# The update gate's input part in the coarse sweeps: written into PSUM by ScalarE for the odd chunks, added by TensorE for the even ones

## The chip, the cores and the metric

The kernel runs on the eight cores of one Trainium2 chip. Four batch rows are computed by cores 0, 2, 4 and 6; the other four cores run the same program on zeros. The metric is the device time of the slowest core in microseconds (us).

## The reference

For each of four batch rows (512 steps of 512 features) a short attention over summed blocks of `x` gives one vector, which is added to every step and normalized; that result is added to `x`. Then a GRU runs over the 512 steps, and its states are added once more:

```python
gi = x @ W_ih + b_ih
gh = h @ W_hh + b_hh
r = jax.nn.sigmoid(i_r + h_r)
z = jax.nn.sigmoid(i_z + h_z)
n = jnp.tanh(i_n + r * h_n)
h_new = (1.0 - z) * n + z * h
```

## The kernel before, in words

The GRU isn't run step by step. The kernel sweeps over the whole sequence: a sweep takes the states of the sweep before, computes all gates for all steps with matrix products, and then runs only the linear recurrence h = z h + (1 - z) n, which one scan of VectorE does for 256 steps. There are twelve sweeps: INPUT, five coarse ones, MID, four fine ones and FINAL. A sweep has eight items. An item is one half of the sequence (`seg`, 256 steps) and one chunk of 128 features (`chunk`); `ORDER` names the eight in turn, and in it chunks 0, 1, 0, 1, 2, 3, 2, 3 follow each other, so that items with an even number have an even chunk and items with an odd number an odd one. Items are numbered through the sweeps: INPUT has 0 to 7, the coarse sweeps 8 to 47, MID 48 to 55, then come the fine ones.

One coarse item i goes through the engines like this:

- TensorE (`products`): one product with the identity adds the stored input part `gi16` of the reset gate into the bank `p_rn`, one that of the update gate into the bank `p_z` (L786). Then there are twelve products of `whh16` with the states (L804), four chunks h in turn, each with one product for r, n and z. Before the products of chunk h it waits for that chunk's scan (`h_ready`). With `BEHIND = 3` the last chunk of an even item needs the scan of item i-3, that of an odd item the scan of item i-4.
- ScalarE: sigmoid of r (L391, `wk_sb<-p_rn`), tanh of the item before (L422, `x_sb<-p_rn`), sigmoid of -z (L403, `wo_sb<-p_z`) and of z, in place in PSUM (L404, `p_z<-p_z`).
- VectorE: (products + bias) * r (L593), plus the input part of n (L602, this feeds the tanh), and after the addend has come the scan (L624, `h<-p_z,h,add`). For the last coarse sweep there is one more operation per item, a scaled copy of the new states in fp16 (L633, `x1T<-h`, `small_states`).
- GpSimd: the addend (1 - z) n (L306, `add<-wo_sb,x_sb`), after the tanh.

The order on each engine is fixed when the program is built: `steps` gives each kind of operation a lag for the coarse, MID, fine and other sweeps, and sorts item number plus lag. Queues are in order, so an instruction that waits holds back all that stand behind it. There are three banks `p_rn` (`RN_BANKS`) and five banks `p_z` (`Z_BANKS`): item i may use its `p_z` bank once the scan of item i-5 has read it. In the fine sweeps and FINAL ScalarE copies the update gate's kept part into `p_z` ahead of the products (`seed`, L416), and TensorE waits for the count `seeded`.

Of the kernel before, what the change touches and what calls it, by code (L numbers as in the profile page):

```python
# [32 lines left out]
N_COARSE = 5  # L33
# [4 lines left out]
Z_BANKS = 5  # L38
# [4 lines left out]
GATE_R, GATE_Z, GATE_N, GATES = 0, 1, 2, 3  # L43
# [4 lines left out]
def cond_resid_gru(nc, x, h0, q, rms_w, wkT, woT, ln_g, ln_b, w_ih, w_hh, b_ih, b_hh, out):  # L48
# [5 lines left out]
    ITEMS = SEGS * C  # L54
# [5 lines left out]
    with ExitStack() as ctx:  # L60
# [28 lines left out]
        ident16 = sb("ident16", [P, P], F16)  # L89
# [92 lines left out]
        def kind(i):  # L182
            return SWEEPS[i // ITEMS]

        def seg(i):
            s = ORDER[i % ITEMS][0]
            return slice(s * L, s * L + L)

        def chunk(i):
            return ORDER[i % ITEMS][1]  # L190
# [32 lines left out]
        def update(i):  # L223
            return p_z[i % Z_BANKS][:, 0:L]
# [8 lines left out]
        def steps(*lags):  # L233

            order = []
            for n, (coarse, mid, fine, whole) in enumerate(lags):
                slot = -1.0
                for i in range(TOTAL):  # L240

                    slot = max(i + {COARSE: coarse, MID: mid, INPUT: whole}.get(kind(i), fine), slot + 1e-4)
                    order.append((slot, i, n))
            return [(i, n) for _, i, n in sorted(order)]
# [5 lines left out]
        def next_is_mid(i):  # L250
            return kind(i) == COARSE and SWEEPS[i // ITEMS + 1] == MID

        def columns_read(i):

            s = seg(i)
            return slice(s.start + 1 if s.start else 0, min(s.stop + 1, T))
# [5 lines left out]
        with nc.Block() as block:  # L262
# [16 lines left out]
            @block.gpsimd  # L279
            def _(pool):  # L280
                pool.memset(ident[:], 0.0).then_inc(id_zero, 1)
                pool.wait_ge(id_zero, 1)
                pool.affine_select(out=ident[:], in_=ident[:], compare_op=ALU.not_equal, fill=1.0, base=0,
                                   pattern=[[-1, P]], channel_multiplier=1).then_inc(id_made, 1)

                def narrowed(i):

                    if kind(i) == INPUT:
                        pool.wait_ge(grz_ready, i + 1)
                        pool.tensor_copy(gi16[chunk(i)][:, :, seg(i)], gi[:, chunk(i), 0:2, seg(i)]  # L290
                                         ).then_inc(gi16_ready, 1)

                def low_part(i):

                    if kind(i) == MID:
                        c, s = chunk(i), seg(i)
                        pool.wait_ge(base_high_ready, i % ITEMS + 1)
                        pool.tensor_tensor(base_low[:, c, :, s], grz[:, i % SLOTS], base_high[:, c, :, s],
                                           ALU.subtract).then_inc(base_low_ready, 1)

                def addend(i):
                    pool.wait_ge(n_ready, i + 1)
                    pool.wait_ge(z_ready, i + 1)
                    if i >= SLOTS:
                        pool.wait_ge(h_ready, i - SLOTS + 1)
                    pool.tensor_tensor(add[:, i % SLOTS, :], zc[:, i % SLOTS, :], nt[:, i % SLOTS, :], ALU.mult  # L306
                                       ).then_inc(add_ready, 1)

                def change(i):

                    s = seg(i)
                    if differs(i):
                        pool.wait_ge(h_ready, i + 1)
                        pool.wait_ge(steps_far, 2)
                        cols = slice(s.start + 1, s.stop + 1)
                        pool.tensor_tensor(d16[(i // ITEMS + 1) % 2][:, chunk(i), cols],  # L316
                                          states_out(i)[:, chunk(i), cols], at_mid[:, chunk(i), cols], ALU.subtract
                                          ).then_inc(d_ready, 1)

                def movement(i):  # L320

                    if kind(i) == FINAL:
                        m, s = i % ITEMS, seg(i)
                        cols = slice(s.start + 1, s.stop + 1)
                        pool.wait_ge(h_ready, i + 1)
                        if m >= 2:
                            pool.wait_ge(sq_ready, m - 1)
                        pool.tensor_tensor(moved[:, m % 2, :], h_fin[:, chunk(i), cols], h_cur[:, chunk(i), cols],
                                           ALU.subtract).then_inc(moved_ready, 1)

                for i, step in steps((2.2, 2.75, 2.5, 2.5), (4.05, 3.5, 3.6, 4.2), (1.65, 2.1, 3.3, 1.6),
                                    (2.25, 3.2, 2, 1.75), (3.6, 3.7, 3.8, 3.7)):
                    (addend, change, narrowed, low_part, movement)[step](i)

            @block.scalar
            def _(act):
# [72 lines left out]

                def seed(i):  # L410

                    if kind(i) in (FINE, FINAL):
                        act.wait_ge(h_ready, i - Z_BANKS + 1)
                        if SWEEPS[i // ITEMS - 1] == MID:
                            act.wait_ge(grz_ready, i + 1 - (N_COARSE + 1) * ITEMS)
                        act.copy(update(i), base_z[:, chunk(i), seg(i)]).then_inc(seeded, 1)  # L416

                def tanh(i):
                    act.wait_ge(npre_ready, i + 1)
# [30 lines left out]
                                   scale=WEIGHTS_LOW).then_inc(whh_low_ready, 1)  # L450

                for i, step in steps((1, 1.3, 1.2, 1.3), (1.6, 2.15, 1.75, 1.3), (2.2, 2.65, 1.95, 2.2),
                                    (2.4, 1.85, 5.3, 2.9), (4.2, 4.55, 4.3, 3.85), (0, -0.35, -0.2, 0)):
                    (reset_gate, update_gate, tanh, far, squared, seed)[step](i)
                    if step != 2:
                        continue
                    if 3 <= i < 3 + C:
                        low_weights_scaled(i - 3)
                    if i == 0:
                        for n in range(N // SEGS, N):  # L460
                            x1_out(n)
                    elif i <= C:

                        act.wait_ge(whh_in, 16 * C)
                        act.copy(whh16[:, i - 1, :], whh_sb[:, i - 1, :]).then_inc(whh16_ready, 1)

            @block.vector
            def _(dve):
# [178 lines left out]
                    dve.tensor_tensor(o_sb[:, n, :], x1[:, n, :], out_banks[n][:], ALU.add).then_inc(out_ready, 1)  # L647

                last = TOTAL - 1
                for i, step in steps((0.3, 1, 1.6, 1), (0.75, 1.45, 1.3, 1.3), (2.35, 3.15, 2.95, 2.3),  # L650
                                    (1.25, 1.85, 1.45, 1.8), (2.87, 3.18, 2.73, 4.35), (5, 5.35, 5, 4.4)):
                    if i == last and step in (1, 2):

                        output(step - 1)
                    (preactivations, reset_product, recurrence, argument, small_states, settled)[step](i)
                    if step == 2 and i < 2 + C:
                        if 2 <= i:
                            low_weights_made(i - 2)
                    if i == last and step == 2:
                        for n in range(N // SEGS, N):  # L660
                            output(n)
# [9 lines left out]
            def _(pe):  # L671
# [58 lines left out]
                def products(i):  # L730
# [16 lines left out]
                    if i >= RN_BANKS:  # L747

                        j = i - RN_BANKS
                        pe.wait_ge(n_ready, j + 1)  # L750
                    if i >= Z_BANKS and kind(i) not in (FINE, FINAL):

                        pe.wait_ge(h_ready, i - Z_BANKS + 1)
                    if kind(i) in (INPUT, MID):
# [25 lines left out]
                    if kind(i) == COARSE:  # L780
                        if k == 1 and first:
                            pe.wait_ge(whh16_ready, C)
                            pe.wait_ge(ident16_made, 1)
                            pe.wait_ge(gi16_ready, 6 if m == 0 else ITEMS)
                        for g in (GATE_R, GATE_Z):
                            pe.matmul(places[g], ident16[:], gi16[c][:, g, s], start=True, stop=False,  # L786
                                      skip_group_check=True)
                    else:
                        if SWEEPS[k - 1] == MID:

                            pe.wait_ge(base_low_ready, m + 1)
                        for g in (GATE_R, GATE_N):
                            pe.matmul(places[g], ident16[:], base_high[:, c, KEPT[g], s], start=(g != GATE_N),  # L793
                                      stop=False, skip_group_check=True)
                            pe.matmul(places[g], ident16[:], base_low[:, c, KEPT[g], s], start=False, stop=False,  # L795
                                      skip_group_check=True)
                        pe.wait_ge(seeded, i + 1 - ITEMS * (N_COARSE + 2))
                    for n, h in enumerate(in_order(i)):
                        if kind(i) == COARSE:
                            pe.wait_ge(h_ready, item_of(i, h) + 1)  # L800
# [176 lines left out]
```

## Time and profile before

| | |
|---|---|
| median of 3 runs | 251.16 us (251.04 to 251.22) |
| the profiled execution | 250.81 us |
| its span, slowest core (7) | 249.1 us |
| TensorE, VectorE, ScalarE, GpSimd busy | 96%, 75%, 69%, 47% of the span |

The span is the time from the first to the last instruction of a core; 1.7 us of the execution lie around it. A matmul's busy time is modelled and longer than the distance from one matmul to the next, so a TensorE that shows as busy may still have short waits: the distance between starts tells more. By the starts in the trace, INPUT's products run from 37.5 to 79.9 us, the coarse sweeps from 79.9 to 141.4, MID from there to 162.6, and the fine sweeps and FINAL up to 239.

### The profile page before, as it was taken

The page shows a single profiled execution, that of the slowest core. Times are in us where ns is not written, and L with a number is a line of the kernel's source. Part 1 is how long each engine was busy: PE and PEld are TensorE (multiplying, and loading weights), DVE is VectorE, ACT ScalarE, POOL GpSimd, SP SyncE. Part 2 cuts the span into 40 slices and gives each one's busy share as a digit, 9 for nine tenths or more (in the row PEclk, how much of TensorE's full clock was granted, in tenths as well). Part 3 has the DMA queues.
Part 4 walks back from the last instruction along what each step waited for, and adds up shares of the span by engine and source line. Part 5 has one row for each costly group of instructions (what it writes and reads, how often), then busy time and mean ns, then how long its engine had stood idle before and what let it go on. Part 6 is the DMA issues. An engine that isn't in the chain of part 4 may idle for free.

```text
span 249.1 us, 5353 instructions; the slowest of 8 cores (247.9 to 249.1 us)
## 1 busy us (share of the span) xinstructions
PE 239.3 (96%) x1800; PEld 196.5 (79%) x1800; DVE 187.6 (75%) x409; ACT 171.1 (69%) x502; POOL 117.6 (47%) x170
## 2 busy tenths in 40 slices
PE   8999999999999999999999999987999999999992
PEld 7931478888888888888888888875888888888781
DVE  1141597245767899999999989878888888888885
ACT  2003322464886987777778758896988888888982
POOL 1000000222232444444444419998777767777971
PEclk9657999999999999999999999999999999999998
DMA  6999910000000000000000000000000000000013
GB/s 146 294 321 351 341 74 0 3 0 0 1 3 0 0 3 0 5 1 0 3 3 0 1 3 1 3 0 0 4 1 3 0 4 1 0 3 3 0 43 128
DMA packets 3087, 10.87 MB, mean 44 GB/s; under 512 B 738, under 2 KB 738, under 8 KB 2804
## 3 DMA queue, kind: packets, MB, share of 16 engines
q1 hardware_dynamic: 2592, 10.49, 12.9%
q8 instruction: 14, 0.23, 0.4%
q10 hardware_dynamic: 468, 0.05, 0.2%
q14 instruction: 13, 0.11, 0.1%
HBM read 9.49 MB, written 1.05 MB: 42 GB/s over the span
## 4 chain that ended last, share of the span: by engine, by line
PE 61%; DVE 13%; ACT 5%; issue 4%; POOL 3%; ACTq 0%; POOLq 0%; DVEq 0%
PE p_rn L804 24%; PE p_z L804 11%; PE p_rn L774 11%; PE p_z L774 6%; PE p_rn L795 3%; PE p_rn L793 3%; DVE p_rn L593 2%; DVE p_rn L602 2%; DVE h L624 2%; PE p_rn L786 1%; PE p_z L786 1%; ACT y L387 1%; DVE wih_sb L578 1%; POOL d L316 1%; DVE xb L647 1%
## 5 line engine op out<-in xcount | busy, mean ns | idle before, releaser
L306 POOL TENSOR_TENSOR add<-wo_sb,x_sb 128x256 f32<-128x256 f32 x96 | 69.9, 729 | 69.7 <-ACT x_sb L422 50.1
L804 PE MATMUL p_rn<-d,whh 128*128 128x256 f16 x320 | 56.0, 273 | 2.9 <-POOL d L316 2.8
L804 PE MATMUL p_rn<-h,whh 128*128 128x256 f16 x320 | 54.8, 273 | 0.0
L422 ACT ACTIVATE x_sb<-p_rn 128x256 f32<-128x256 f32 x96 | 36.8, 383 | 12.3 <-DVE p_rn L590 4.4
L804 PE MATMUL p_z<-d,whh 128*128 128x256 f16 x160 | 43.6, 272 | 0.0
L804 PE MATMUL p_z<-h,whh 128*128 128x256 f16 x160 | 43.6, 272 | 0.0
L391 ACT ACTIVATE wk_sb<-p_rn 128x256 f32<-128x256 f32 x80 | 30.8, 385 | 14.8 <-PE p_rn L804 14.4
L602 DVE TENSOR_TENSOR p_rn<-p_rn,gi 128x256 f32<-128x256 f32 x88 | 38.0, 431 | 2.8
L804 PEld LDWEIGHTS p_rn<-d,whh 128*128 128x128 f16 x320 | 29.5, 98 | 11.5 <-POOL d L316 8.2
L624 DVE TENSOR_TENSOR_SCAN h<-p_z,h,add 128x256 f16<-128x256 f32 x48 | 35.8, 746 | 0.1
L804 PEld LDWEIGHTS p_rn<-h,whh 128*128 128x128 f16 x320 | 31.0, 98 | 4.2 <-DVE h L624 0.4
L404 ACT ACTIVATE p_z<-p_z 128x256 f32<-128x256 f32 x80 | 31.8, 398 | 0.0
L624 DVE TENSOR_TENSOR_SCAN h_cur<-p_z,h_cur,add 128x256 f32<-128x256 f32 x40 | 29.7, 742 | 2.0 <-POOL add L306 2.0
L290 POOL CAST gi_sb<-gi 128x512 f16<-128x512 f32 x8 | 4.9, 611 | 55.3 <-DVE gi L569 55.3
L403 ACT ACTIVATE wo_sb<-p_z 128x256 f32<-128x256 f32 x80 | 30.8, 385 | 0.0
L774 PE MATMUL p_rn<-x1T,wih_sb 128*128 128x256 f32 x128 | 29.0, 380 | 0.2 <-issue 0.2
L316 POOL TENSOR_TENSOR d<-h_cur,h 128x256 f16<-128x256 f32 x40 | 27.1, 676 | 0.7 <-DVE h_cur L624 0.4
L774 PEld LDWEIGHTS p_rn<-x1T,wih_sb 128*128 128x128 f32 x128 | 24.2, 190 | 3.6 <-issue 0.4
L596 DVE TENSOR_TENSOR p_rn<-p_rn,wk_sb 128x256 f32<-128x256 f32 x40 | 17.2, 431 | 9.8 <-ACT wk_sb L391 9.6
L593 DVE SCALAR_TENSOR_TENSOR p_rn<-p_rn,bhh_sb,wk_sb 128x256 f32<-128x256 f32 x48 | 22.6, 472 | 2.5 <-ACT y L387 2.2
L677 PE MATMUL p_rn<-blank 128*128 128x256 f16 x125 | 19.7, 302 | 1.1 <-DVE blank L469 1.1
L677 PEld LDWEIGHTS p_rn<-blank 128*128 128x128 f16 x125 | 15.4, 126 | 5.4 <-issue 2.3
(140 smaller groups left out, 413.3 us busy)
## 6 DMA issues: line engine op xcount, KB each, us to landing
wih_sb<-w_ih SPq DMA_DIRECT2D x4, 768.0 KB, 16.1
whh_sb<-w_hh SPq DMA_DIRECT2D x4, 768.0 KB, 22.1
x_sb<-x SPq DMA_DIRECT2D x4, 256.0 KB, 4.8
wk_sb<-wkT SPq DMA_DIRECT2D x1, 1024.0 KB, 10.8
wo_sb<-woT SPq DMA_DIRECT2D x1, 1024.0 KB, 13.2
out<-xb SPq DMA_DIRECT2D x4, 256.0 KB, 2.1
norm_rows<-ln_b ACTq DMA_DIRECT2D x1, 2.0 KB
norm_rows<-ln_g ACTq DMA_DIRECT2D x1, 2.0 KB
```

Of the source, the lines that this page charges most:

```text
L306: pool.tensor_tensor(add[:, i % SLOTS, :], zc[:, i % SLOTS, :], nt[:, i % SLOTS, :], ALU.mult).then_inc(add_ready, 1)
L316: pool.tensor_tensor(d16[(i // ITEMS + 1) % 2][:, chunk(i), cols], states_out(i)[:, chunk(i), cols], at_mid[:, chunk(i), cols], ALU.subtra ...
L391: act.activation(rs[:, i % SLOTS, :], products_r(i), ACT.Sigmoid).then_inc(r_ready, 1)
L403: act.activation(zc[:, i % SLOTS, :], pre, ACT.Sigmoid, scale=-1.0)
L404: act.activation(update(i), pre, ACT.Sigmoid).then_inc(z_ready, 1)
L422: act.activation(nt[:, i % SLOTS, :], products_n(i), ACT.Tanh).then_inc(n_ready, 1)
L593: dve.scalar_tensor_tensor(out=products_n(i), in0=products_n(i), scalar=b_n, in1=r, op0=ALU.add, op1=ALU.mult).then_inc(rhn_ready, 1)
L602: dve.tensor_tensor(products_n(i), products_n(i), gi[:, chunk(i), GATE_N, seg(i)], ALU.add).then_inc(npre_ready, 1)
L624: dve.tensor_tensor_scan(states[:, chunk(i), s.start + 1:s.stop + 1], update(i), add[:, i % SLOTS, :], states[:, chunk(i), s.start:s.start ...
L677: pe.matmul(place[:, 0:L], blank[:, 0:P], blank[:], start=True, stop=True)
L774: last = pe.matmul(places[g], wih_sb[:, h, columns(g)], x1T[:, h, s], start=(h == 0 and g != GATE_N), stop=(h == C - 1), skip_group_check= ...
L804: last = pe.matmul(places[g], whh16[:, h, columns(g)], states_of(i, h)[:, h, s], start=False, stop=(n == C - 1), skip_group_check=True)
```

## The change

For odd chunks of the coarse sweeps the update gate's input part isn't added by a product with the identity. ScalarE copies it (`gi`, in fp32) into the `p_z` bank, as `seed` does in the fine sweeps, and TensorE waits for the copy. For even chunks all stays. 20 of the 40 coarse items are touched. Before its copy ScalarE waits for the scan of item i-5, and for the items of the first coarse sweep for INPUT's `gi`; TensorE no longer waits for that scan itself in these items.

Four coarse lags are set anew as well: GpSimd's addend, VectorE's `preactivations` and `argument`, and ScalarE's `far` and `seed`.

```diff
+        def copied(i):
+
+            return kind(i) in (FINE, FINAL) or kind(i) == COARSE and chunk(i) % 2 == 1
+
+        def copies_until(i):
+            return sum(copied(j) for j in range(i + 1))
+
...
-                for i, step in steps((2.2, 2.75, 2.5, 2.5), (4.05, 3.5, 3.6, 4.2), (1.65, 2.1, 3.3, 1.6),
+                for i, step in steps((1.6, 2.75, 2.5, 2.5), (4.05, 3.5, 3.6, 4.2), (1.65, 2.1, 3.3, 1.6),
...
-                    if kind(i) in (FINE, FINAL):
+                    if copied(i):
                         act.wait_ge(h_ready, i - Z_BANKS + 1)
                         if SWEEPS[i // ITEMS - 1] == MID:
                             act.wait_ge(grz_ready, i + 1 - (N_COARSE + 1) * ITEMS)
-                        act.copy(update(i), base_z[:, chunk(i), seg(i)]).then_inc(seeded, 1)
+                        if SWEEPS[i // ITEMS - 1] == INPUT:
+                            act.wait_ge(grz_ready, i + 1 - ITEMS)
+                        kept = gi[:, chunk(i), GATE_Z, seg(i)] if kind(i) == COARSE else base_z[:, chunk(i), seg(i)]
+                        act.copy(update(i), kept).then_inc(seeded, 1)
...
-                                    (2.4, 1.85, 5.3, 2.9), (4.2, 4.55, 4.3, 3.85), (0, -0.35, -0.2, 0)):
+                                    (3, 1.85, 5.3, 2.9), (4.2, 4.55, 4.3, 3.85), (-1.3, -0.35, -0.2, 0)):
...
-                    if i >= Z_BANKS and kind(i) not in (FINE, FINAL):
+                    if i >= Z_BANKS and not copied(i):
...
                         for g in (GATE_R, GATE_Z):
-                            pe.matmul(places[g], ident16[:], gi16[c][:, g, s], start=True, stop=False,
-                                      skip_group_check=True)
+                            if g == GATE_R or not copied(i):
+                                pe.matmul(places[g], ident16[:], gi16[c][:, g, s], start=True, stop=False,
+                                          skip_group_check=True)
...
-                        pe.wait_ge(seeded, i + 1 - ITEMS * (N_COARSE + 2))
+                    if copied(i):
+                        pe.wait_ge(seeded, copies_until(i))
```

The order of the instructions of VectorE and GpSimd is the same with the new lags as with the old ones. ScalarE's order gains the 20 copies and is otherwise the same. Ahead of the copy for item i (here item 13, bank `p_z3`) stands the sigmoid of item i-3, behind it the reset gate of item i-2. ScalarE in the first coarse sweep, items 10 to 12, before:

```order
L391 ACTIVATE wk_sb<-p_rn1 128x256 [waits rn_done]
L422 ACTIVATE x_sb<-p_rn0 128x256 [waits add_ready,npre_ready]
L403 ACTIVATE wo_sb<-p_z0 128x256 [waits add_ready,z_done]
L404 ACTIVATE p_z0<-p_z0 128x256
L391 ACTIVATE wk_sb<-p_rn2 128x256 [waits rn_done]
L422 ACTIVATE x_sb<-p_rn1 128x256 [waits add_ready,npre_ready]
```

The same place of the changed kernel, whose line numbers are other ones (L398 was L391, L432 was L422, L410 and L411 were L403 and L404, L426 was L416):

```order
L398 ACTIVATE wk_sb<-p_rn1 128x256 [waits rn_done]
L432 ACTIVATE x_sb<-p_rn0 128x256 [waits add_ready,npre_ready]
L410 ACTIVATE wo_sb<-p_z0 128x256 [waits add_ready,z_done]
L411 ACTIVATE p_z0<-p_z0 128x256
L426 COPY p_z3<-gi 128x256 [waits grz_ready,h_ready]
L398 ACTIVATE wk_sb<-p_rn2 128x256 [waits rn_done]
```

A copy with a wait of its own has come between the sigmoid of z and the next reset gate, in every second item.

TensorE at item 11 (`p_rn2`, `p_z1`), the two products with the identity and the first with the weights, before:

```order
L786 MATMUL p_rn2<-gi16_sb,ident16 128x256 [waits h_ready,n_ready]
L786 MATMUL p_z1<-gi16_sb,ident16 128x256
L804 MATMUL p_rn2<-h16_1,whh16 128x256 [waits h_ready]
L804 MATMUL p_rn2<-h16_1,whh16 128x256
L804 MATMUL p_z1<-h16_1,whh16 128x256
```

The same place of the changed kernel:

```order
L797 MATMUL p_rn2<-gi16_sb,ident16 128x256 [waits n_ready]
L816 MATMUL p_rn2<-h16_1,whh16 128x256 [waits h_ready,seeded]
L816 MATMUL p_rn2<-h16_1,whh16 128x256
L816 MATMUL p_z1<-h16_1,whh16 128x256
```

The second product with the identity is gone, the wait for the bank's last scan has left the first, and the first product with the weights waits for `seeded` too.

## Rows read from the trace of the kernel before

**Rows 1.** The page: its head and busy time by engine (share, count of instructions)

```profile
span 249.1 us, 5353 instructions; the slowest of 8 cores (247.9 to 249.1 us)
PE 239.3 (96%) x1800; PEld 196.5 (79%) x1800; DVE 187.6 (75%) x409; ACT 171.1 (69%) x502; POOL 117.6 (47%) x170
```

**Rows 2.** Stretches: busy PE, PEld, DVE, ACT, POOL; then PEclk, DMA

```profile
98.00:131.00 33.00, 33.00 (x304) 29.39 (x302) 32.25 (x66) 25.93 (x87) 15.56 (x22) 1.00 0.01 2
164.00:175.00 11.00, 8.69 (x77) 7.00 (x75) 8.03 (x17) 8.94 (x30) 9.89 (x15) 1.00 0.00 0
```

**Rows 3.** Timeline, TensorE, first coarse sweep: start us, duration us, then what

```profile
84.54 0.27 PE L786 MATMUL p_rn<-gi_sb,ident 128*128 128x256 f16 x1
84.65 0.27 PE L786 MATMUL p_z<-gi_sb,ident 128*128 128x256 f16 x1
...
86.07 0.27 PE L786 MATMUL p_rn<-gi_sb,ident 128*128 128x256 f16 x1
```

**Rows 4.** Timeline, VectorE, early and later in the coarse sweeps

```profile
84.56 0.43 DVE L602 TENSOR_TENSOR p_rn<-p_rn,gi 128x256 f32<-128x256 f32 x1
84.90 0.74 DVE L624 TENSOR_TENSOR_SCAN h<-p_z,h,add 128x256 f16<-128x256 f32 x1
85.56 0.47 DVE L593 SCALAR_TENSOR_TENSOR p_rn<-p_rn,bhh_sb,wk_sb 128x256 f32<-128x256 f32 x1
86.06 0.43 DVE L602 TENSOR_TENSOR p_rn<-p_rn,gi 128x256 f32<-128x256 f32 x1
...
98.40 0.74 DVE L624 TENSOR_TENSOR_SCAN h<-p_z,h,add 128x256 f16<-128x256 f32 x1
...
99.92 0.75 DVE L624 TENSOR_TENSOR_SCAN h<-p_z,h,add 128x256 f16<-128x256 f32 x1
```

**Rows 5.** Timeline, ScalarE and GpSimd, first coarse sweep

```profile
85.03 0.38 ACT L422 ACTIVATE x_sb<-p_rn 128x256 f32<-128x256 f32 x1
...
85.57 0.39 ACT L404 ACTIVATE p_z<-p_z 128x256 f32<-128x256 f32 x1
86.16 0.38 ACT L391 ACTIVATE wk_sb<-p_rn 128x256 f32<-128x256 f32 x1 [0.20 <-PE p_rn L804]
...
85.49 0.73 POOL L306 TENSOR_TENSOR add<-wo_sb,x_sb 128x256 f32<-128x256 f32 x1 [0.97 <-ACT x_sb L422]
```

**Rows 6.** Timeline, ScalarE, first fine sweep

```profile
166.66 0.41 ACT L404 ACTIVATE p_z<-p_z 128x256 f32<-128x256 f32 x1
166.97 0.39 ACT L416 COPY p_z<-wih_sb 128x256 f32<-128x256 f32 x1
167.25 0.41 ACT L422 ACTIVATE x_sb<-p_rn 128x256 f32<-128x256 f32 x1
```

**Rows 7.** Timeline, VectorE, ScalarE and GpSimd, last coarse sweep

```profile
133.29 0.43 DVE L602 TENSOR_TENSOR p_rn<-p_rn,gi 128x256 f32<-128x256 f32 x1
133.66 0.75 DVE L624 TENSOR_TENSOR_SCAN h<-p_z,h,add 128x256 f16<-128x256 f32 x1
134.32 0.47 DVE L593 SCALAR_TENSOR_TENSOR p_rn<-p_rn,bhh_sb,wk_sb 128x256 f32<-128x256 f32 x1
134.70 0.55 DVE L633 TENSOR_SCALAR x1T<-h 128x257 f16<-128x257 f16 x1
135.16 0.42 DVE L602 TENSOR_TENSOR p_rn<-p_rn,gi 128x256 f32<-128x256 f32 x1
...
136.81 0.42 DVE L602 TENSOR_TENSOR p_rn<-p_rn,gi 128x256 f32<-128x256 f32 x1
...
134.43 0.72 POOL L306 TENSOR_TENSOR add<-wo_sb,x_sb 128x256 f32<-128x256 f32 x1 [0.81 <-DVE h L624]
136.07 0.72 POOL L306 TENSOR_TENSOR add<-wo_sb,x_sb 128x256 f32<-128x256 f32 x1 [0.92 <-ACT x_sb L422]
```

**Rows 8.** The chain that ended last, pieces in order of time: start, us, what

```profile
131.91 0.23 PE p_rn L804 x2
...
143.81 0.66 DVE h L624
```

More of the change, by code:

```diff
@@ L649, in _ @@
                 last = TOTAL - 1
-                for i, step in steps((0.3, 1, 1.6, 1), (0.75, 1.45, 1.3, 1.3), (2.35, 3.15, 2.95, 2.3),
-                                    (1.25, 1.85, 1.45, 1.8), (2.87, 3.18, 2.73, 4.35), (5, 5.35, 5, 4.4)):
+                for i, step in steps((1.3, 1, 1.6, 1), (0.75, 1.45, 1.3, 1.3), (2.35, 3.15, 2.95, 2.3),
+                                    (1.15, 1.85, 1.45, 1.8), (2.87, 3.18, 2.73, 4.35), (5, 5.35, 5, 4.4)):
                     if i == last and step in (1, 2):
```

## The prediction

> **What bounds the kernel now.** Read first is the page: the slowest core's span is 249.1 us, with TensorE busy for 96% of it [rows 1]. That is a modelled share, so the starts are needed. In the coarse sweeps one product of 256 columns follows another by 0.11 us (L786 at 84.54 and 84.65), and one item's fourteen products take 1.53 us, from the first product of item 10 to that of item 11 [rows 3]. The table of stretches shows no idle TensorE between 98 and 131 us, at a granted clock of 1.00, which is 2.4 GHz [rows 2]. So here TensorE sets the pace: 40 items at this pace are the 61.4 us from 79.9 to 141.4, 0.1094 per product.
>
> The same row has VectorE busy for 32.25 of 33 us [rows 2], and its timeline is where this change is decided. Its loop per coarse item is L593, L602, scan. Early, VectorE is behind and goes as fast as it can: the scan follows L602 by 0.34, L593 follows the scan by 0.66 and L602 follows L593 by 0.50 (it reads what L593 wrote), and the sum is 1.50. From the scan at 84.90 to that at 98.40 are nine items, 13.50 us, again 1.50 each [rows 4]. With the next scan, at 99.92, it has caught up: the step is 1.52, and from there to the scan at 133.66 [rows 4, 7] 22 items take 33.74 us, 1.534 each. That is TensorE's pace. VectorE thus has a floor of 1.50 just below TensorE's 1.53.
>
> Third is the chain of waits. Up to 132 us it lies on TensorE, then it leaves TensorE and stays with VectorE, ScalarE and GpSimd through the last coarse sweep, to the scan at 143.81 [rows 8]. In that sweep VectorE has the fp16 copy L633 too. At 134.70 it takes 0.55 and ends at 135.25, 0.1 after GpSimd's addend ended (134.43 + 0.72 = 135.15), and L602 starts at 135.16, 0.01 after that addend. The next L602, at 136.81, again starts just as the addend ends (136.07 + 0.72 = 136.79) [rows 7]. So there the loop is addend, L602, tanh, addend, 1.64 us long, with TensorE not in it.
>
> **The change, part by part.** *Products removed:* 20 of 0.11 us, 2.2 us of TensorE's queue [rows 3]. An odd item needs 1.42 and an even one 1.53, on average 1.48. That lies below VectorE's 1.50, so TensorE stops being the bound and only part of the 2.2 us is gained.
>
> *What VectorE then sets.* Up to the scan at 98.40 it runs at its floor already and nothing changes. From there to the scan at 133.66 are 23 items in 35.26 us [rows 4, 7]; at 1.50 they take 34.50. Gain: 0.76.
>
> *The entry to the last coarse sweep.* That sweep's loop starts from GpSimd's addend. In TensorE's pace the addend starts 134.43 - 133.29 = 1.14 after its L602 [rows 7], since ScalarE takes the tanh behind the next item's reset gate, which waits for TensorE. At VectorE's floor the same distance is 85.49 - 84.56 = 0.93 (tanh at 85.03) [rows 4, 5]: 0.21 less. L602 itself loses 0.02 of the gain, since it stood 0.37 ahead of its scan and then stands 0.34 ahead. The addend ends at 135.15 - 0.76 + 0.02 - 0.21 = 134.20, and L602 can start at 134.21 rather than 135.16. VectorE is ready by then: the scan is at 132.90, L593 at 133.56, L633 at 133.94. Gain in all: 0.95. The rest of this loop waits for nothing else, so it keeps its 1.64 per item and hands the 0.95 on.
>
> *TensorE at the floor.* An even item's last three products need the scan of item i-3. TensorE then waits some 0.05 us in every second item (3.00 less 27 products of 0.1094). When it enters MID it has run one product less since its last such wait, and what it then waits for, the fp16 copies, comes 0.95 earlier. MID, the GpSimd-bound passage behind it and the fine sweeps hang on one another only, there is no load left, and they move as a whole by 0.95.
>
> *The 20 copies on ScalarE.* The same copy (SBUF to PSUM, 128x256) exists in the fine sweeps: it starts 0.31 after the sigmoid of z, and the next instruction 0.28 after it [rows 6]. Place it in the early pattern, with the scan at 84.90: tanh 85.03, sigmoid of z 85.57, copy 85.88, free for the next reset gate at 86.16. That is when this reset gate starts now, so it isn't delayed [rows 5]. The copy's own wait, for the scan of item i-5, here the one at 84.90, ends at 85.64, before 85.88 [rows 4]. The next tanh waits for L602 (86.06 + 0.43 + 0.04 = 86.53); behind the reset gate, which issues for 0.28, ScalarE is free at 86.44. Cost 0, with 0.09 to spare, and if that is used up another 0.15 in the addend, which would end at 86.53 + 0.46 + 0.73 = 87.72, ahead of the scan due at 84.90 + 3.00 = 87.90. Without this cover a copy costs 0.28 per odd item, 17 of them before the last coarse sweep, 4.8 us.
>
> *The wait `seeded` on TensorE.* The copy for item i stands before the reset gate of item i-2, so it ends more than an item ahead of its use. Cost 0. *The lags:* the order of VectorE and GpSimd is unchanged, so they cost and bring nothing by themselves.
>
> *Contention.* The trace before has no copy beside coarse work. From below: nothing. From above: scans take 0.74 at the floor and 0.75 in TensorE's pace [rows 4], so neighbours do shift VectorE by about 0.01. If both PSUM operations and the scan suffered that, 23 items of 0.012 would give back 0.28 and leave 0.67. I take 0, since the row of the early pattern already has ScalarE beside VectorE all the time. The Trainium skill (PSUM — Partial Sum Buffer, section Specifications) holds that ScalarE and VectorE reach PSUM at full bandwidth when they use different banks, as here; by that rule the gain is the full 0.95, by the upper bound from the rows 0.67.
>
> **Sum.** 250.81 - 0.95 = 249.86 for the profiled execution. It stands 0.35 under the median, so a median of 251.16 - 0.95 = 250.2.
>
> **Rivals.** *The copies eat the gain.* VectorE's floor rises with them, by contention or because tanh comes a little late. With 0.01 to 0.03 per item the gain shrinks to between 0.7 and 0, some 250.8. For it: VectorE has no idle time at all at the floor. Against: the copy fits into time in which ScalarE now waits. Chance 0.17.
>
> *Slower: ScalarE's queue.* A copy that holds ScalarE longer than 0.28 + 0.09 + 0.15 = 0.52 delays the scan in each odd item. The delay must pass 0.07 per pair of items (2 times 0.034) before the result is slower than now, so it decides from about 0.6 us a copy. With 0.7, each of 17 pairs loses 0.18 against the floor, 3.1 less the gained 0.95: 253.3. For it: ScalarE is the only engine that gets work, and in order. Against: 0.28 in the row [rows 6]. Chance 0.08.
>
> *The clock.* TensorE would now wait briefly in every second item. If the granted clock fell to 1.2 GHz, the eight items of one sweep alone would take 8 times 1.48 more, 11.8 us. Against: from 164 to 175 us TensorE is busy for 8.69 of 11 us and the clock stays at 1.00 [rows 2]. Chance 0.02. The Trainium skill (TensorE: Matmul & The Clock Gate, section on psum-queue depth-cycling) tells of a kernel whose short idle times between groups of matmuls made the clock go back and forth; no row here shows that.
>
> *More than forecast.* If VectorE's floor isn't a floor, because what spaces its instructions is the neighbours' pace, the gain goes towards TensorE's 2.2 us, 249.3 or so. Against: L593 starts before the scan's end and L602 0.03 after L593's, so there is nothing left between them. Chance 0.07.
>
> *No effect,* because another wait takes over at once, for instance the one of an odd item for the scan of item i-4: 251.2. Against: that wait is 1.5 us less tight than the even item's. Chance 0.04.
>
> **How the numbers follow.** The forecast, gain 0.6 to 1.1, gets 0.62. What a measurement of this kernel can tell from no change is about 0.2%, 0.5 us. Faster by more: 0.62 + 0.07 and a third of the first rival, 0.74. Slower by more: 0.10. The rest, 0.16, is no difference. The range reaches from 249.7 (the upper end of the forecast, and some of what lies beyond it) to 251.0 (most of the eaten gain); it leaves out the slower cases, part of the larger gain and no effect.
>
> **What would show it.** In the profile of the changed kernel: scans 1.50 apart through to the last coarse sweep; TensorE with a short wait in every second coarse item; the first L602 of the last coarse sweep behind a copy L633 at 134.2 instead of 135.2; MID and all behind it earlier by the same 0.95; copies with 0.28 to the next instruction, and reset gates that wait for TensorE. Scans at 1.51 to 1.53 mean the first rival, a tanh that starts late behind a reset gate the second. I'm wrong if VectorE's operations get longer with the copies beside them, or if the passage to MID doesn't hand the gain on.

## The result and the profile after

The changed kernel takes 249.93 us (median of 9 runs, 249.57 to 250.76) against 251.06 us of the kernel before, timed beside it (9 runs). The ratio is 0.9962, with a 95% interval of 0.9946 to 0.9977: faster by 0.4%. The forecast was 250.2 against 251.16, a ratio of 0.9962. The profiled execution took 249.57 us with a span of 247.9 us. Its page (head, busy time, and the shares of the chain that ended last):

```profile
span 247.9 us, 5337 instructions; the slowest of 8 cores (246.6 to 247.9 us)
PE 237.9 (96%) x1780; PEld 193.2 (78%) x1780; DVE 186.6 (75%) x409; ACT 178.2 (72%) x522; POOL 117.4 (47%) x170
PE 41%; DVE 29%; issue 8%; ACT 5%; POOL 3%; ACTq 0%; POOLq 0%; DVEq 0%
```

Against [rows 1] TensorE has 20 instructions less and ScalarE 20 more, with 7.1 us more of busy time. TensorE's busy share hasn't moved and would suggest that it is as much the bound as before. The chain says otherwise. In the kernel before this line of the page was:

```profile
PE 61%; DVE 13%; ACT 5%; issue 4%; POOL 3%; ACTq 0%; POOLq 0%; DVEq 0%
```

The chain's share on TensorE was 61% and is 41%, that of VectorE was 13% and is 29%. TensorE still looks busy since a matmul counts 0.27 us when the next starts 0.11 later, and a wait of 0.03 us doesn't show in that.

The row of the changed kernel for 98 to 131 us (busy PE, PEld, DVE, ACT, POOL; PEclk; DMA), to be read beside the first of [rows 2]:

```profile
98.00:131.00 33.00, 33.00 (x299) 28.08 (x297) 32.25 (x67) 31.03 (x100) 15.98 (x22) 1.00 0.01 2
```

ScalarE's busy time has gone from 25.93 to 31.03, TensorE's clock stays at 1.00. VectorE's timeline in the same stretch, against [rows 4]:

```profile
98.11 0.74 DVE L634 TENSOR_TENSOR_SCAN h<-p_z,h,add 128x256 f16<-128x256 f32 x1
98.78 0.47 DVE L603 SCALAR_TENSOR_TENSOR p_rn<-p_rn,bhh_sb,wk_sb 128x256 f32<-128x256 f32 x1
99.27 0.43 DVE L612 TENSOR_TENSOR p_rn<-p_rn,gi 128x256 f32<-128x256 f32 x1
99.61 0.74 DVE L634 TENSOR_TENSOR_SCAN h<-p_z,h,add 128x256 f16<-128x256 f32 x1
```

The step from scan to scan is 1.50 where it was 1.53 [rows 4, 7], and it is 1.50 for all 32 steps from item 8 to item 40. TensorE has a short wait in every even item, ahead of its last three products, 0.14 from start to start where others have 0.11:

```profile
86.77 0.27 PE L816 MATMUL p_z<-h,whh 128*128 128x256 f16 x1
86.91 0.39 PE L816 MATMUL p_rn<-h,whh 128*128 128x256 f16 x2
```

VectorE's scan and the copy on ScalarE, at the place that [rows 5] shows without a copy:

```profile
84.61 0.75 DVE L634 TENSOR_TENSOR_SCAN h<-p_z,h,add 128x256 f16<-128x256 f32 x1
...
85.28 0.39 ACT L411 ACTIVATE p_z<-p_z 128x256 f32<-128x256 f32 x1
85.58 0.38 ACT L426 COPY p_z<-gi 128x256 f32<-128x256 f32 x1
85.88 0.40 ACT L398 ACTIVATE wk_sb<-p_rn 128x256 f32<-128x256 f32 x1
86.24 0.38 ACT L432 ACTIVATE x_sb<-p_rn 128x256 f32<-128x256 f32 x1
```

The copy starts 0.30 after the sigmoid of z and the reset gate follows 0.30 later, 1.27 after the scan at 84.61. In [rows 4, 5] the reset gate came 1.26 after its scan. The tanh is 0.36 behind the reset gate, so it waits for VectorE and not for the copy. And the entry to the last coarse sweep, VectorE and then GpSimd, against [rows 7]:

```profile
132.27 0.43 DVE L612 TENSOR_TENSOR p_rn<-p_rn,gi 128x256 f32<-128x256 f32 x1
132.62 0.74 DVE L634 TENSOR_TENSOR_SCAN h<-p_z,h,add 128x256 f16<-128x256 f32 x1
...
133.65 0.37 DVE L643 TENSOR_SCALAR x1T<-h 128x257 f16<-128x257 f16 x1
133.94 0.42 DVE L612 TENSOR_TENSOR p_rn<-p_rn,gi 128x256 f32<-128x256 f32 x1
134.27 0.73 DVE L634 TENSOR_TENSOR_SCAN h<-p_z,h,add 128x256 f16<-128x256 f32 x1
...
133.20 0.73 POOL L313 TENSOR_TENSOR add<-wo_sb,x_sb 128x256 f32<-128x256 f32 x1 [0.77 <-ACT x_sb L432]
```

The addend starts 0.93 after its L612 (1.14 in [rows 7]). It ends at 133.93, the next L612 starts at 133.94, and the step between these two scans is 1.65 instead of 1.84.

Times from the span's start aren't good for comparing executions, since the load phase ends at another moment in each: INPUT's first product starts between 36.0 and 38.2 us by core and run. Counted from this product, the last coarse scan of a kernel is the same on all cores to within 0.03 us (0.19 in the run with the tanh ahead and 0.07 in the one with late copies), its last scan to within 0.07 to 0.28. The table has medians over the eight cores, in us; the last coarse scan is that of item 47, the last product of MID is the last one with the fp16 copies.

| from INPUT's first product | scan of item 8 | step, items 17 to 40 | last coarse scan | last product of MID | last scan |
|---|---|---|---|---|---|
| before | 47.40 | 1.533 | 108.19 | 125.04 | 205.39 |
| changed | 47.40 | 1.500 | 107.25 | 124.09 | 204.39 |
| all 40 copied | 47.70 | 1.500 | 107.55 | 124.39 | 204.72 |
| no input part for odd items | 47.40 | 1.500 | 107.26 | 124.10 | 204.43 |
| before, no L602 in coarse items | 47.05 | 1.533 | 107.05 | 124.66 | 204.99 |
| changed, no L602 in coarse items | 47.31 | 1.476 | 104.97 | 122.59 | 202.95 |
| before, tanh ahead of reset gate | 47.40 | 1.686 | 113.45 | 130.29 | 210.63 |
| changed, copies late | 48.01 | 1.831 | 119.90 | 136.92 | 217.25 |
| changed, fp16 copies on GpSimd | 47.40 | 1.500 | 106.54 | 124.15 | 204.51 |
| the same, two on ScalarE, early | 47.40 | 1.500 | 107.88 | 124.59 | 204.93 |
| the same, two on ScalarE, later | 47.40 | 1.500 | 105.75 | 123.35 | 203.69 |
| changed, once more | 47.40 | 1.500 | 107.26 | 124.10 | 204.42 |

### The profile page after: what moved, and what is told of

It is laid out like the page before. It is cut to its first block, busy times and chain, and to the rows that moved or that the text cites. A ratio compares the mean times of both kernels' runs of the same rounds, so it can differ in the third digit from the quotient of the medians.

```text
span 247.9 us, 5337 instructions; the slowest of 8 cores (246.6 to 247.9 us)
## 1 busy us (share of the span) xinstructions
PE 237.9 (96%) x1780; PEld 193.2 (78%) x1780; DVE 186.6 (75%) x409; ACT 178.2 (72%) x522; POOL 117.4 (47%) x170
## 4 chain that ended last, share of the span: by engine, by line
PE 41%; DVE 29%; issue 8%; ACT 5%; POOL 3%; ACTq 0%; POOLq 0%; DVEq 0%
PE p_rn L816 12%; DVE h L634 12%; PE p_rn L784 11%; DVE p_rn L603 8%; PE p_z L784 6%; PE p_z L816 5%; PE p_rn L804 3%; PE p_rn L806 3%; DVE p_rn L612 3%; ACT y L394 1%; DVE wih_sb L588 1%; POOL d L323 1%; DVE xb L657 1%; DVE y L586 1%; POOL add L313 1%
## 5 line engine op out<-in xcount | busy, mean ns | idle before, releaser
L816 PE MATMUL p_rn<-h,whh 128*128 128x256 f16 x320 | 55.6, 273 | 0.2 <-DVE h L634 0.2
L432 ACT ACTIVATE x_sb<-p_rn 128x256 f32<-128x256 f32 x96 | 37.0, 385 | 12.4 <-DVE p_rn L600 4.1
L612 DVE TENSOR_TENSOR p_rn<-p_rn,gi 128x256 f32<-128x256 f32 x88 | 38.0, 431 | 2.8
L398 ACT ACTIVATE wk_sb<-p_rn 128x256 f32<-128x256 f32 x80 | 31.1, 388 | 6.6 <-PE p_rn L816 6.2
L816 PEld LDWEIGHTS p_rn<-h,whh 128*128 128x128 f16 x320 | 29.7, 97 | 6.7 <-DVE h L634 1.1
L411 ACT ACTIVATE p_z<-p_z 128x256 f32<-128x256 f32 x80 | 31.7, 396 | 0.0
L410 ACT ACTIVATE wo_sb<-p_z 128x256 f32<-128x256 f32 x80 | 30.6, 382 | 0.0
```

The lines of the kernel that those rows point to most:

```text
L398: act.activation(rs[:, i % SLOTS, :], products_r(i), ACT.Sigmoid).then_inc(r_ready, 1)
L410: act.activation(zc[:, i % SLOTS, :], pre, ACT.Sigmoid, scale=-1.0)
L411: act.activation(update(i), pre, ACT.Sigmoid).then_inc(z_ready, 1)
L432: act.activation(nt[:, i % SLOTS, :], products_n(i), ACT.Tanh).then_inc(n_ready, 1)
L612: dve.tensor_tensor(products_n(i), products_n(i), gi[:, chunk(i), GATE_N, seg(i)], ALU.add).then_inc(npre_ready, 1)
L816: last = pe.matmul(places[g], whh16[:, h, columns(g)], states_of(i, h)[:, h, s], start=False, stop=(n == C - 1), skip_group_check=True)
```

## The experiments

**Is VectorE's floor what took the rest? All coarse items copied.**

```diff
-            return kind(i) in (FINE, FINAL) or kind(i) == COARSE and chunk(i) % 2 == 1
+            return kind(i) in (FINE, FINAL) or kind(i) == COARSE
```

> All 40 coarse items get their update gate's input part by ScalarE's copy, none by a product with the identity: TensorE loses another 20 products, 2.2 us, ScalarE gains another 20 copies. Measure: the distance from INPUT's first product to the last coarse scan, 108.19 us before and 107.25 in the changed kernel, and within it the 23 items up to the last coarse sweep, 35.26 before and 34.50 in the changed kernel. Theory (VectorE's floor of 1.50 per item sets the coarse pace): nothing more is gained, 107.2 to 107.3, median equal to the changed kernel's within 0.2 us, TensorE waits 0.1 us more per pair of items. Rival (TensorE still sets part of the pace): up to 2.2 us less, 105.1. Rival (ScalarE's queue is near its limit; 1.09 us of four sigmoids and tanh plus 0.28 per item leave 0.13): longer than 107.3 by up to 0.1 per item, 111.

Median 250.56 us, ratio to the kernel before 0.998 (0.997 to 0.999). Another 2.2 us of TensorE's work gone brought nothing: the step stayed at 1.500. The kernel even lost 0.3 us, all of it before the first coarse scan (47.70 against 47.40). ScalarE's timeline in this run shows where:

```profile
82.27 0.38 ACT L411 ACTIVATE p_z<-gi 128x256 f32<-128x256 f32 x1
82.58 0.36 ACT L426 COPY p_z<-gi 128x256 f32<-128x256 f32 x1
82.87 0.38 ACT L398 ACTIVATE wk_sb<-p_rn 128x256 f32<-128x256 f32 x1
83.15 0.38 ACT L432 ACTIVATE x_sb<-p_rn 128x256 f32<-128x256 f32 x1
```

There, behind item 7's gates, all are waiting for ScalarE, and the added copy (of item 10) puts off the reset gate of item 8 and the tanh of item 7 by its 0.29. In the steady part ScalarE has room for a copy per item, four instructions of some 0.27 and one of 0.29 in 1.50. The rival that feared a full queue was wrong there, and right at the one place without slack. The expectation had the median within 0.2 us of the changed kernel's, and it is 0.6 longer (250.56 against 249.93); the traces account for 0.33 of that at the last scan, and the rest stays unexplained.

**Did the 20 copies cost anything?** In this run the odd items get neither product nor copy of the update gate's input part. The edit, abridged: `copied` is false for coarse items, `bare` names the odd ones, and for these the first product with the weights starts the bank. As the results then differ, the flag that starts the exact repeat is held at zero, here and in the next two runs.

```diff
-                            if g == GATE_R or not copied(i):
+                            if g == GATE_R or not bare(i):
...
-                                             start=False, stop=(n == C - 1), skip_group_check=True)
+                                             start=(bare(i) and n == 0 and g == GATE_Z), stop=(n == C - 1), skip_group_check=True)
```

> The odd coarse items get no input part of the update gate at all, neither as product nor as copy (the computation leaves it out; the flag that starts the exact repeat is held at zero so that the time stays that of the sweeps). TensorE's queue is as in the changed kernel, ScalarE's as in the kernel before. Theory (the 20 copies lie in time in which ScalarE waited, and slow nobody): the distance from INPUT's first product to the last coarse scan stays at 107.25 us within 0.05. Rival (the copies cost something, by contention in PSUM or a late tanh): it is shorter than 107.25, by 0.01 per item 0.3 us.

The last coarse scan stands at 107.26 against 107.25. The copies cost the scans nothing, neither as time in a queue nor by contention.

**What is the change worth without that floor?** Both kernels without VectorE's second operation in the coarse items (the edit without the line of the flag).

```diff
-                    elif kind(i) in (COARSE, MID):
+                    elif kind(i) == COARSE:
+                        dve.scalar_tensor_tensor(out=products_n(i), in0=products_n(i), scalar=b_n, in1=r,
+                                                 op0=ALU.add, op1=ALU.mult).then_inc(npre_ready, 1)
+                    elif kind(i) == MID:
...
-                    if kind(i) != INPUT:
-                        dve.wait_ge(rhn_ready, i - ITEMS + 1)
+                    if kind(i) not in (INPUT, COARSE):
+                        dve.wait_ge(rhn_ready, i - ITEMS * (N_COARSE + 1) + 1)
```

> The kernel before, with VectorE's second operation of each coarse item left out (the new gate's input part isn't added; the flag is held at zero). VectorE's loop has then scan and one operation, about 1.04 us per item. Theory: TensorE sets the pace throughout, 1.534 per item, and the last coarse sweep's loop through the addend is gone; the last coarse scan then stands some 1 to 2 us earlier than the 108.19 us of the kernel before. It serves as the base of the next run.

> The changed kernel with the same operation of VectorE left out in the coarse items (the flag is held at zero). Theory (VectorE's floor took the rest of the gain): with the floor out of the way the change is worth its 20 products in full, so the distance from INPUT's first product to the last coarse scan is 2.2 us (2.0 to 2.2) shorter than in the same kernel without the change. Rival (something else than VectorE, such as ScalarE's queue or the waits for the scans of item i-3, caps it): a difference of about 0.95 again, or anything well below 2.

In the second kernel VectorE now waits in every item. Its timeline:

```profile
98.57 0.75 DVE L637 TENSOR_TENSOR_SCAN h<-p_z,h,add 128x256 f16<-128x256 f32 x1 [0.40 <-POOL add L313]
99.23 0.47 DVE L603 SCALAR_TENSOR_TENSOR p_rn<-p_rn,bhh_sb,wk_sb 128x256 f32<-128x256 f32 x1
99.99 0.75 DVE L637 TENSOR_TENSOR_SCAN h<-p_z,h,add 128x256 f16<-128x256 f32 x1 [0.29 <-POOL add L313]
```

The steps are 1.42 and 1.53 in turn, thirteen and fourteen products of 0.11; in the first of the two kernels they are 1.53 from item 9 to item 46. The last coarse scans lie 2.07 apart (107.05 and 104.97 in the table, rounded), as do the last products of MID, and the one execution of each took 251.08 and 248.94 us. That is the products' 2.2 us nearly in full; with VectorE as it is the same change brings 0.95. It is VectorE that keeps the rest.

The floor belongs to VectorE's order of work as well as to the work. Of the 1.50, 0.50 lies between L593 and the L602 that reads what L593 wrote; the fp16 copy, which doesn't wait for L593, follows it by 0.38 [rows 7]. Whether another order, with the scan between the two, would lower the floor by up to this 0.12 no run tests.

**The tanh behind the reset gate.** In the kernel before, one lag:

```diff
-                for i, step in steps((1, 1.3, 1.2, 1.3), (1.6, 2.15, 1.75, 1.3), (2.2, 2.65, 1.95, 2.2),
+                for i, step in steps((1, 1.3, 1.2, 1.3), (1.6, 2.15, 1.75, 1.3), (1.95, 2.65, 1.95, 2.2),
```

> The kernel before, with one coarse lag changed: ScalarE takes the tanh of item i-1 ahead of the reset gate of item i instead of behind it. TensorE keeps setting the pace. Theory (0.21 us of the gain came from the tanh standing behind a reset gate that waits for TensorE, so that the addend, with which the last coarse sweep's loop begins, started late): the addend starts 0.93 us after its L602 instead of 1.14, the scans up to the last coarse sweep stay where they are (within 0.02), and the last coarse scan comes 0.2 us earlier, 108.0 instead of 108.19 us after INPUT's first product. Rival (the entry to the last sweep is set by VectorE or TensorE): no shift, 108.19. Rival (reset gates now late): later than 108.19.

A miss: 255.81 us (one run), steps of 1.686. ScalarE, then VectorE, in this run:

```profile
98.18 0.39 ACT L422 ACTIVATE x_sb<-p_rn 128x256 f32<-128x256 f32 x1 [0.47 <-DVE p_rn L602]
98.46 0.38 ACT L391 ACTIVATE wk_sb<-p_rn 128x256 f32<-128x256 f32 x1
...
97.71 0.43 DVE L602 TENSOR_TENSOR p_rn<-p_rn,gi 128x256 f32<-128x256 f32 x1
98.06 0.74 DVE L624 TENSOR_TENSOR_SCAN h<-p_z,h,add 128x256 f16<-128x256 f32 x1
98.87 0.49 DVE L593 SCALAR_TENSOR_TENSOR p_rn<-p_rn,bhh_sb,wk_sb 128x256 f32<-128x256 f32 x1
99.40 0.43 DVE L602 TENSOR_TENSOR p_rn<-p_rn,gi 128x256 f32<-128x256 f32 x1
```

The tanh starts 0.47 after its L602 as expected (the addend 0.93 after it), but now the reset gate stands behind a tanh that waits for VectorE, and VectorE's next L593 waits for the reset gate: L602, tanh, reset gate, L593, L602 is a loop of 1.69 us. In the old order the reset gate was ready ahead of time. My expectation had this as a rival ("reset gates now late") without a price. The 0.2 us of the entry are thus not isolated by an experiment; what shows them is the step across the entry, 1.84 before and 1.65 in the changed kernel.

**The copy's place in the queue.** The changed kernel with `seed`'s old coarse lag:

```diff
-                                    (3, 1.85, 5.3, 2.9), (4.2, 4.55, 4.3, 3.85), (-1.3, -0.35, -0.2, 0)):
+                                    (3, 1.85, 5.3, 2.9), (4.2, 4.55, 4.3, 3.85), (0, -0.35, -0.2, 0)):
```

> The changed kernel, with the copies at their old place in ScalarE's order (coarse lag 0 instead of -1.3): the copy for item i stands behind the reset gate of item i-1, which itself waits for TensorE to finish item i-1. Theory (the place of the copy is what made it free): TensorE reaches item i as the copy is only about to start, and waits in every odd item for the reset gate's issue and the copy, about 0.28 + 0.38 + 0.1 = 0.75 us, less the 0.11 us of the product that can still go ahead: 16 to 20 items times some 0.5 us over VectorE's floor, 6 to 12 us slower than the changed kernel. Rival (the place doesn't matter, there is slack everywhere): no change.

263.17 us (one run), 13 more than the changed kernel; the right direction, and more than the expected 6 to 12. TensorE in this run, one odd item:

```profile
100.64 0.27 PE L797 MATMUL p_rn<-gi_sb,ident 128*128 128x256 f16 x1
101.44 0.39 PE L816 MATMUL p_rn<-h,whh 128*128 128x256 f16 x2 [0.53 <-ACT p_z L426]
```

The first product is followed by the next after 0.80 instead of 0.11. A pair of items takes 3.66 us instead of 3.00. The copy is the same, of the same length; only its place makes it free. The other four of the five lags that the change sets anew leave the order of the work as it was: the traces of both kernels show the same sequence on VectorE and GpSimd, and on ScalarE the 20 copies are the only difference.

**Which engine's time goes on into MID?** The fp16 copies of the last coarse sweep moved to GpSimd, with the same body (`small_states`, left out here), behind the addend of item i+1:

```diff
-                                    (2.25, 3.2, 2, 1.75), (3.6, 3.7, 3.8, 3.7)):
-                    (addend, change, narrowed, low_part, movement)[step](i)
+                                    (2.25, 3.2, 2, 1.75), (3.6, 3.7, 3.8, 3.7), (3.1, 3, 3, 3)):
+                    (addend, change, narrowed, low_part, movement, small_states)[step](i)
```

> The changed kernel, with the fp16 copies of the last coarse sweep (L633 of the kernel before) moved from VectorE to GpSimd, behind the addend of the next item. Theory (in the last coarse sweep the loop addend, fp16 copy, L602, tanh, addend sets 1.64 us per item, since the fp16 copy on VectorE ends only after GpSimd's addend): VectorE goes back to its floor of 1.50, and the seven items save 0.14 each, 1.0 us, and the entry's 0.2; the copies themselves come up to 0.3 us later relative to their scans, so the end of the kernel gains 0.5 to 1.1 us over the changed kernel: 248.9 to 249.4. Rival (GpSimd's form of the copy is slow, over 0.7 us): the addends come late and the gain is lost or turned, 249.9 or more.

The first half holds: the scans stay 1.50 apart to item 47, and the last coarse scan is 0.7 earlier than in the changed kernel. But the median is 250.29 us (ratio 0.9967, 0.9957 to 0.9977), not the expected 248.9 to 249.4, and no better than the changed kernel's 0.9962. The rival, a slow copy on GpSimd, had named this outcome by way of late addends; the steps of 1.50 show that the addends aren't late, and the time goes elsewhere. GpSimd, then TensorE:

```profile
141.50 0.74 POOL L313 TENSOR_TENSOR add<-wo_sb,x_sb 128x256 f32<-128x256 f32 x1
142.20 0.87 POOL L343 TENSOR_SCALAR x1T<-h 128x257 f16<-128x257 f16 x1
...
142.23 0.27 PE L784 MATMUL p_z<-x1T,xb 128*128 128x256 f16 x1
143.12 0.28 PE L782 MATMUL p_rn<-h,whh 128*128 128x256 f16 x1 [0.62 <-POOL x1T L343]
```

TensorE waits in MID's first item for item 45's copy, which GpSimd begins only behind an addend and needs 0.87 us for. The same wait stands in the changed kernel, for VectorE's copy of item 45, and is shorter: its products there start 0.33 apart, at 141.97 and 142.30.

MID has 192 products, and behind this wait they are back to back but for one pause of 0.06 us at most. That suggests that MID's end is TensorE's time and not VectorE's: 124.15 here, 124.09 in the changed kernel, though the last coarse scan is 0.7 earlier here. To test it, the two copies of items 44 and 45 went to ScalarE, behind the sigmoid of z of item i+1 (abridged; TensorE waits for them by `late_small`):

```diff
+                    if i in ON_ACT:
+                        cols = columns_read(i)
+                        act.wait_ge(h_ready, i + 1)
+                        act.activation(at_mid_small[:, chunk(i), cols], at_mid[:, chunk(i), cols], ACT.Copy,
+                                       scale=1.0 / WEIGHTS_LOW).then_inc(late_small, 1)
```

> As the run with the fp16 copies on GpSimd, but the two of items 44 and 45, which TensorE needs first in MID, are made by ScalarE right behind the sigmoid of the next item's z; the other six stay on GpSimd. Theory (what goes on into MID is TensorE's time, and there it waited 0.79 us for item 45's copy, which stood behind an addend on GpSimd): this wait falls to under 0.1 us, the last product of MID stands at about 123.4 us after INPUT's first product (124.09 in the changed kernel, 124.15 with all copies on GpSimd), and the kernel takes 0.6 to 0.8 us less than the changed one, some 249.3. Rival (MID's pace is set by VectorE's or GpSimd's backlog, whenever TensorE starts): the last product of MID stands within 0.2 us of 124.1, and the time is that of the changed kernel.

250.54 us (ratio 0.9981, 0.997 to 0.9993), a miss, and slower than the changed kernel timed beside it (below): I had put the copies one item too early, where each blocks ScalarE until its scan is over (idle for 1.21 and 1.08 us). Two steps from scan to scan are 2.58. One item later (lag 3.65 instead of 2.65):

> The run before had ScalarE's two fp16 copies one item too early in its queue: the copy of item 44 stood behind the sigmoid of item 45, waited there for the scan of item 44 and held back the reset gate of item 46, which shows as scans 2.58 us apart twice. Here each stands one item later, behind the sigmoid of item i+2, where its scan is 0.3 us over. Theory (TensorE's time is what MID passes on): scans 1.50 apart up to item 47, no wait over 0.15 us of TensorE at the entry to MID, the last product of MID 123.4 to 123.6 us after INPUT's first (124.09 in the changed kernel), 0.5 to 0.7 us less than the changed kernel, 249.3 to 249.5 against 250.0 in the same frame. Rival (the backlog of VectorE or GpSimd sets MID's end): last product of MID at 124.0 or later and no gain.

249.19 us (6 runs, 248.86 to 250.0), ratio to the kernel before 0.9935 (0.9915 to 0.9955). The last product of MID stands at 123.35, 0.74 before the changed kernel's. ScalarE, with the copy for item 44 at 139.90 and free again 0.30 later:

```profile
139.59 0.39 ACT L421 ACTIVATE p_z<-p_z 128x256 f32<-128x256 f32 x1
139.90 0.42 ACT L470 ACTIVATE x1T<-h 128x257 f16<-128x257 f16 x1
140.20 0.39 ACT L408 ACTIVATE wk_sb<-p_rn 128x256 f32<-128x256 f32 x1
```

TensorE enters MID without a wait and has none in it: MID's end is set by TensorE, as the test was to show. The changed kernel was timed again, on the same chip as the run with the copies one item too early:

> The changed kernel once more, unchanged, on the same chip as the run beside it, so that the two can be compared: 0.9962 of the kernel before, about 250.0 us, the last coarse scan 107.25 us and the last product of MID 124.09 us after INPUT's first product, both within 0.03.

249.90 us, ratio 0.9949 (0.9933 to 0.9964), 107.26 and 124.10. The same kernel thus measured 0.9962 and 0.9949 in two timings. The later copies were timed on another chip, and the interval of their ratio (0.9915 to 0.9955) overlaps this one, so that the times alone don't show that this version is faster than the changed kernel; the traces do, by 0.74 us at MID's end (123.35 against 124.09) and 0.70 at the last scan.

## Why the prediction was right, point by point

- *TensorE stops being the bound, VectorE's floor of 1.50 takes over.* Right: 1.500 per item, also with 20 products fewer still. The gain of 0.76 to the last coarse sweep is 96.154 - 95.396 = 0.76 us at item 40's scan (medians over the cores), counted from INPUT's first product.
- *The entry adds 0.19 net.* Right in size, the step across it is 1.65 instead of 1.84: 0.95 at the last coarse scan (108.19 - 107.25), with the addend 0.93 after its L612 instead of 1.14. Shown by the traces, not by an experiment of its own.
- *The copies are free.* Right (107.26 without, 107.25 with them), and so by their place: the same copies later in the queue cost 13 us. In detail it was tighter than written. A copy holds ScalarE for 0.30, not 0.28, and the next reset gate starts directly behind it. I had named reset gates that wait for TensorE as a sign; behind a copy they don't, only in the even items.
- *No contention.* Right: scans of 0.74 and 1.500 with and without copies. The Trainium skill (PSUM — Partial Sum Buffer, section Specifications) gave full bandwidth for ScalarE and VectorE in different banks, and the trace agrees: the step is 1.500 with 0, 20 and 40 copies. The upper bound taken from the rows, 0.28, wasn't used up at all.
- *MID and all behind it move as a whole.* Right: 0.95 at MID's last product, 1.00 at the last scan. The reason was given in part. What MID passes on is TensorE's time. TensorE enters MID 1.06 earlier (102.89 instead of 103.95, medians) and waits 0.11 longer there (0.33 instead of 0.22 from start to start), since the copy that ends this wait comes only 0.95 earlier. So the gain passes through VectorE's copies only as long as TensorE has to wait for them, which the prediction's condition ("if the passage to MID doesn't hand the gain on") left open. The runs with the copies on GpSimd and ScalarE took the two engines apart.
- *TensorE waits some 0.05 us in every second item.* It is 0.03 at the place named, as the distance from product to product there is 0.14 instead of 0.11; another 0.01 lies in the products behind it.
- *The clock.* It stayed at 1.00 in the coarse sweeps, as the rows of the passage behind MID suggested.
- *The sum for the profiled execution,* 249.86, was 0.29 too high. INPUT began at 37.22 in it and at 37.50 in the one before, which has nothing to do with the change.
- *The ratio,* 0.9962 forecast and 0.9962 measured. That all four digits agree is luck: the interval is 0.0015 to either side, and the second timing of the same kernel gave 0.9949. The terms are borne out by the traces, where 0.76 and 0.95 came out to 0.01 us.

Of the rivals, copies that eat the gain were refuted by the run without them (107.26 and 107.25), the larger gain by the run with all items copied, the slow queue by the copies' own rows (0.30 to the next instruction), and no effect by the result.

## What to carry to other kernels

When work is taken off the bounding engine, look for a stretch of the old trace in which the next engine was catching up: its step there is its floor, and the difference between the two steps, not the work removed, is the gain there. Here 0.034 us per item remained of 0.055, and as this held only for the 23 items behind the catching up, 0.76 us in all; the other 0.19 came from a wait at the next stage's entry that the slower pace had lengthened. An operation added to an in-order queue is free only where nobody waits for what stands behind it, and at its old place, later in the queue, the same operation cost 13 us. And before the time of one engine is credited to the next stage, ask which engine that stage starts from.

## What the runs showed of the hardware

In the kernel before and the changed one, VectorE's copy in fp16 of 128x257 elements with a factor took 0.22 us where GpSimd was idle (the shortest of the eight), and otherwise it ended 0.09 us after GpSimd's addend did, however long it had already run: 0.36, 0.37, 0.55 or 0.62 us. In the trace that looks like a slow operation, and it is a wait. Where only the last 0.10 us of an addend lay beside it (the run with the tanh ahead), it took its 0.22. On GpSimd itself the same copy took 0.86, longer than the addend with its two fp32 inputs (0.73), and on ScalarE 0.42, with the next instruction 0.30 after its start. The Trainium skill (SBUF — State Buffer, section Who interferes with whom) says that VectorE in its two-port modes and GpSimd lock each other out for a whole instruction; the traces of these two kernels agree for VectorE behind GpSimd, as all seven copies per core with an addend running end 0.09 after it; the other direction they don't show. L602 took 0.43 beside an addend and 0.42 without. The scan (0.74) and L593 (0.47) always had an addend beside them in the coarse items, and none of them ended a fixed time behind it.
